# Unread bf16 products on TensorE in the waits of attention and ahead of the first gather of the experts

### Which function is being tuned?

```python
h = _L0_tok_ref(...)
h = h + _L0_attn_ref(_layernorm(h, axis=-1), ...)
h = h + _L0_ffn_ref(_layernorm(h, axis=-1), ...)      # 8 experts, one for each token
h = h + _L1_attn_ref(_layernorm(h, axis=-1), ...)     # 16 heads of 16 features, causal
h = h + _L1_ffn_ref(_layernorm(h, axis=-1), ...)      # 8 experts with a capacity, and a shared one

# attention
q, k, v = proj(Wq), proj(Wk), proj(Wv)                # rope on q and k
scores = jnp.einsum('bhqd,bhkd->bhqk', q, k) / jnp.sqrt(dk)
scores = jnp.where(causal_mask, -jnp.inf, scores)
weights = jax.nn.softmax(scores, axis=-1)
out = jnp.einsum('bhqk,bhkd->bhqd', weights, v)
return jnp.einsum('bsi,oi->bso', out.reshape(b, s, h * dk), Wo)

# an expert
h = jax.nn.gelu(t @ w1[e] + b1[e])
y = h @ w2[e] + b2[e]
```

### Which lines change?

Products are added on TensorE whose results nobody reads: they are written into PSUM banks that the next real product there starts afresh. In attention `idle_products` issues bf16 products of the identity with the mask, 128 x 512 each: 8 ahead of the first batch, 3 after each of the first batch's eight pieces, 2 in every unit after the turn of the maxima, and at the end of a batch's first and last unit 1 and 3 into the output bank, behind a wait for the addition that frees it. In each experts stage 14 products of 128 x 512 follow once the row store has landed and the list of rows is being counted out. No other engine's program changes.

```diff
@@ experts, TensorE @@
+                pe.wait_ge(rows_stored, 16)
+                pe.wait_ge(ids_ready, 1)
+                for _ in range(14):
+                    mm(l_ps[:].rearrange("p q n -> p (q n)"), ones_h[:], slot_h[:, 0:4].rearrange("p t n -> p (t n)"),
+                       start=True, stop=True, skip_group_check=True)
                 turn(0)
                 up(0)
                 turn(1)
@@ attention, TensorE @@
                 pe.wait_ge(loaded, 48)
                 pe.wait_ge(made, 13)
 
+                def idle_products(bank, n):
+
+                    for _ in range(n):
+                        mm(bank, ident_h[:], spread(mask_h[:], 1, 4), start=True, stop=True, skip_group_check=True)
+
+                idle_products(s_ps[:, 0], 8)
+
@@
                 def pieces(b, par):
                     for u in range(8):
                         piece(b, par, u)
+                        idle_products(s_ps[:, 0], 3)
@@ def step(b, par, first, last), in the loop over the 4 units a @@
                         turn_max(b, par, a)
+                        idle_products(s_ps[:, 0], 2)
                         if a:
                             turn_back_after(b, a - 1, b, a)
@@
                         if a == 2 and not first:
                             project(b - 1, 1)
+                        if a in (0, 3):
+                            pe.wait_ge(h_done, upto(b - 1) if a else upto(b - 2))
+                            idle_products(o_ps[:], 3 if a else 1)
```

### What does the profiler show before the change?

How to read it: one execution, slowest core, us unless ns; L and a number is a source line. 1 busy time by engine, 2 the same in 40 slices (tenths; PEclk the granted TensorE clock), 3 DMA queues, 4 the chain that set the end, 5 groups by cost and what they waited for, 6 DMA issues and landing times. The chain is left out here.

```text
span 1223.6 us, 20753 instructions
## 1 busy us (share of the span) xinstructions
PE 955.8 (78%) x7684; PEld 704.0 (58%) x7684; DVE 639.4 (52%) x1202; ACT 447.3 (37%) x791; POOL 185.0 (15%) x265
## 2 busy tenths in 40 slices
PE   1049668864999993899997488888888772999997
PEld 1049646651444442799996244555455441999996
DVE  7976436566999965334431434443434336334331
ACT  1036333336888853232232123333333230332231
POOL 1500000000000000222222212122222101122221
PEclk9569969986999997899999678878898585999999
DMA  1000060000110109111110900000000019011110
GB/s 44 0 1 0 0 220 1 0 0 5 36 69 34 69 35 376 69 40 34 31 33 9 395 18 1 1 1 0 0 0 0 2 62 374 23 35 33 36 30 6
DMA packets 18976, 64.89 MB, mean 53 GB/s; under 512 B 6141, under 2 KB 10495, under 8 KB 13920
## 3 DMA queue, kind: packets, MB, share of 16 engines
q1 hardware_dynamic: 14112, 49.31, 10.7%
q0 software_dynamic: 4512, 10.46, 3.0%
q10 hardware_dynamic: 288, 4.26, 0.8%
HBM read 55.39 MB, written 10.45 MB: 54 GB/s over the span
## 5 line engine op out<-in xcount | busy, mean ns | idle before, releaser
L984 PE MATMUL gatec_s_ps<-gatec_e,gatec_diag 64*64 64x512 f32 x1024 | 119.2, 604 | 22.2 <-DVE gatec_diag L896 22.2
L947 ACT ACTIVATE gatec_e<-gatec_e 128x2048 f32<-128x2048 f32 x64 | 120.1, 1908 | 23.9 <-DVE gatec_e L888 23.4
L1427 ACT ACTIVATE moe1c_hid<-moe1c_h_ps,moe1c_wa 128x128 f32<-128x128 f32 x192 | 54.8, 368 | 141.2 <-PE moe1c_h_ps L1518 141.2
L1427 ACT ACTIVATE moe0c_hid<-moe0c_h_ps,moe0c_wa 128x128 f32<-128x128 f32 x184 | 52.5, 368 | 131.6 <-PE moe0c_h_ps L1518 131.6
L454 PE MATMUL s4b_prod<-s4b_vd,s4b_cw 128*64 128x64 f32 x1024 | 61.0, 227 | 50.0 <-DVE s4b_cw L419 50.0
L1758 DVE TENSOR_REDUCE attn_qk<-attn_s_ps 128x4 f32<-128x512 f32 x64 | 58.4, 954 | 72.4 <-PE attn_s_ps L1935 72.1
L1518 PEld LDWEIGHTS moe1c_h_ps<-moe1c_xt,moe1c_wa 128*128 128x128 f32 x768 | 90.8, 194 | 2.9 <-issue 1.8
L1518 PE MATMUL moe1c_h_ps<-moe1c_xt,moe1c_wa 128*128 128x128 f32 x768 | 91.2, 278 | 1.2 <-DVE moe1c_xt L1372 1.2
L454 PEld LDWEIGHTS s4b_prod<-s4b_vd,s4b_cw 128*64 128x64 f32 x1024 | 60.9, 142 | 50.4 <-ACT s4b_vd L430 50.4
L1518 PEld LDWEIGHTS moe0c_h_ps<-moe0c_xt,moe0c_wa 128*128 128x128 f32 x736 | 87.5, 195 | 2.9 <-issue 1.8
L1518 PE MATMUL moe0c_h_ps<-moe0c_xt,moe0c_wa 128*128 128x128 f32 x736 | 87.9, 279 | 1.2 <-DVE moe0c_xt L1372 1.2
(11 more groups left out here) (425 smaller groups left out, 1588.4 us busy)
## 6 DMA issues: line engine op xcount, KB each, us to landing
tower_w_all<-f_w SPq DMA_DIRECT2D x9, 1028.0 KB, 17.1
moe_w_all<-f_w SPq DMA_DIRECT2D x9, 1024.0 KB, 22.8
moe_w_all<-f_w SPq DMA_DIRECT2D x8, 1028.0 KB, 13.1
room<-f_w SPq DMA_DIRECT2D x8, 1024.0 KB, 4.8
rows<-tower_h ACTq DMA_DIRECT2D x2, 2080.0 KB, 12.8
gate_ab<-a_neg SPq DMA_DIRECT2D x1, 4096.0 KB, 12.9
tower_h<-h_mid SPq DMA_DIRECT2D x1, 1536.0 KB, 8.9
moe_b_all<-f_b SPq DMA_DIRECT2D x1, 1152.0 KB, 6.9
```

What stands on the lines that cost most here:

```text
L947: nc.scalar.activation(part, part, ACT.Exp).then_inc(e_ready, 1)
L984: last = mm(s_ps[par][to, r, cols], lhs[of], rhs[of, cols], start=start, stop=stop)
L1427: nc.scalar.activation(hid[:, par, m], h_ps[par][:, m], gelu, bias=wa[:, par, DC * FF + m:DC * FF + m + 1]).then_inc(hid_ready, 1)
```

### How long did it take before?

| | us |
|---|---|
| time before, median of 3 runs | 1221.87 (1218.36 to 1228.99) |
| the profiled execution, its own time | 1225.76 |
| the profiled execution, span | 1223.6 |
| TensorE (PE) busy in the span | 955.8 |
| its weight loads (PEld), beside the products | 704.0 |
| VectorE (DVE) busy | 639.4 |
| ScalarE (ACT) busy | 447.3 |
| GpSimd (POOL) busy | 185.0 |
| mean granted clock of TensorE | 0.871 |

### What was expected?

The prediction took TensorE to set the pace in attention, busy 202.93 of 240 us. Its terms, 24 + 5 + 2 + 4 - 5 = 30 us gained, gave 1192 us, with a range of 1177 to 1211 us.

### Faster or slower?

The edit saved 2.7% of the run time.

The time went from 1222.3 us (four executions, 1218.4 to 1229.0) to 1188.2 us (four, 1186.9 to 1190.7), a ratio of 0.973 with a 95% interval of 0.970 to 0.976: about 34 us, where 30 were forecast. The spans of the two profiled executions are 1223.6 and 1188.6 us, 35.0 us apart.

The account below looks back on a forecast made before the run.

Parts of the forecast that it names:

- The work at half clock in the steady batches: Attention, window of 240 us: half clock costs 28 us of TensorE's busy time, of which 85%, 24 us, comes back.
- the spill: Attention: added products run over the waits by about 0.15 us at each of 32 units, a cost of 5 us.
- the first batch: Attention, first batch: the added products give 2 us.
- the last stretch: Last 40 us of attention: half clock costs 0.37 of 28.61 us, 11 us, of which half, 5 us, comes back.
- the experts: Both experts stages: first projection starts at full clock, saving 0.35 of 5.67 us, 2 us each, 4 us together.
- The price of the half clock: Attention: loss is busy time times one minus granted clock, 0.14 of 202.93 us, 28 us; 85% returned, 24 us.
- The step on what makes the clock fall: Attention: the clock falls after idle time ending in a 1.16 us wait, not after a 0.46 us wait alone.
- The way to the other side: Attention: products don't hold the clock, losing some 0.4 us at each of 32 units, about 1234 us; slower by over 1%: 0.04.

### Why was the prediction right in sign and near in size?

**The main cause.** TensorE's granted clock no longer falls in attention. In the six batches between the first batch's pieces and the last stretch (the six steady batches) it went from 0.84 to 1.00, and the 216.8 us that they took became 193.6 us; with the first batch's pieces (23.9 to 19.3 us) and the last stretch (77.9 to 70.9 us) that is 34.9 of the 35.0 us between the two traces. What holds the clock is the busy time of the added products, where the idle time was. With all those of attention at 64 in place of 512 columns, the same instructions behind the same waits, the kernel took 1215.5 us, and with the same twelve a batch in one lump in place of the waits, 1236.3 us.

That the forecast of 30 us came within 4 us of the measured 34 is in part luck. The work at half clock in the steady batches was near: 24 us forecast for a window of 240 us, 23.3 us measured in the six batches of 217 us. Four other terms missed, and the misses went both ways: the spill (5 us, measured 1.5), the first batch (2 us, measured 4.7), the last stretch (5 us, measured 7.0) and the experts (4 us, measured at most 0.7).

**The price of the half clock.** The prediction took TensorE's busy time times one minus its granted clock as the loss, 0.14 of 202.93 us, and gave back 85%. Measured over the six steady batches, 0.16 of 184.13 us is 29.5 us, and 23.3 us came back, 79%. Of the missing 6 us only 1.3 are of the kind that the prediction had set against the sum. The Trainium skill, page "TensorE: Matmul & The Clock Gate", section "HAM oscillation — how this bites in real kernels", takes the throttled time times one half as the cold penalty; by that rule an estimate is 0.32 of 216.83 us (a mean clock of 0.84 between 1.00 and 0.50), halved, 34.7 us. This case does not reach it: the six batches gave back 23.3 us, two thirds of it.

**Why not all of it came back.** The prediction charged 5 us for products spilling over the waits, 0.15 us at each of 32 units. That term was too large. At full clock the stretch from the turn of the maxima to the next scores at a batch's end takes 3.94 us in the kernel before, 3.95 us with only the products at the unit ends, and 3.95 us with the pair as well, so these cost nothing. Only the one product at the end of a batch's first unit stands in no wait: it puts the next scores off by 0.22 us (2.13 us after the projection in place of 1.91 us), in every batch but the last, 1.5 us in all and 1.3 us in the six batches.

The larger part of the 6 us is that waits for other engines come out once the products are fast. TensorE was idle for 216.8 - 184.1 = 32.7 us in the six batches before, and is idle for 193.6 - 171.9 = 21.7 us after. The 72 added products take 15.6 us (0.22 us each, from the 0.65 us that three of them take out of one wait). Idle time and added products together are 37.3 us, 4.6 us more than the idle time before. Of these, 1.3 us are the product that stands in no wait, which leaves an estimate of 3.3 us of longer waits. The turn of the maxima in a batch's first unit, for one, waits 0.58 us for VectorE at full clock (at 767.9 us of the trace after) and not at all at half clock (at 781.6 us of the trace before), where the products ahead of it last as long as VectorE needs. The last 1.6 us are that the old products' busy time fell by 27.9 us and not by 29.5 us.

**The first batch's pieces.** Forecast 2 us, for which the prediction gave no working; measured 4.7 us. The first three added products still ran at half clock and took 1.49 us, but the clock was up after the second piece, and from there three took 0.81 us.

**The last stretch.** Forecast 5 us, measured 7.0 us over the 71 us to the end of attention, 6.2 us of it from the last batch's first turn of the maxima on; the clock there is 0.93 and not 1.00. In the last batch no pieces of a next one stand between the units, its waits for the exponentials are up to 1.57 us long, and the clock fell behind the second of them.

**The experts.** Forecast 4 us, measured 0 in the second stage (36.93 us from routing to the first product up both times, 184.6 and 184.7 us from there on) and at most 0.7 us in the first. With these products taken out of both stages the kernel took 1191.8 us (1189.3 to 1194.7) in place of 1188.2 us; the traces put only some 1.2 us of that into the experts stages, and whether the rest is more than scatter stays open. The step that failed is that the first projection would start at full clock and stay there. In the second stage the clock had been brought to 1.00 and held through 4.10 us without work, so that the turn of the rows ran at full clock (0.44 us in place of 0.69 us). It fell as the product up began, and that product took 5.41 us, where it took 5.2 to 6.3 us in the five kernels without these products. In the first stage the added products ended 1.44 us ahead of the turn, and the clock fell within the first microsecond and a half of the product up, which took 5.44 us against 5.71 us. The prediction had the products end before the rows arrive, and gave the idle time behind them no cost.

**The step on what makes the clock fall.** The prediction read it as the idle time ahead of the batch's end, with the wait of 1.16 us as its last part, and held that the fall does not follow a unit with a wait of 0.46 us alone. That is half of it. Filling the ends alone gave 9 of 34 us (1213.0 us), the small waits of 0.46 us alone 17 us (1204.8 us), and either alone left falls in some batches. Partial doses hold in some batches and not in others, and the runs scatter with it: by 15 us in sixteen executions with nothing filled, by 12 us in ten with only the unit ends filled, and by 4 us in four where all are filled. No run here shows a threshold. The Trainium skill, page "TensorE: Matmul & The Clock Gate", section "A second HAM failure mode: psum-queue depth-cycling", has a kernel whose clock oscillates because TensorE idles briefly and often between groups of products; this trace agrees, with falls behind waits of 0.98 to 1.16 us in a stretch that is 85% busy.

**The way to the other side** that the prediction named was products that don't hold the clock and spill at each of 32 units, 1234 us. Twelve products a batch in one place, at the end of its first unit, took 1236.3 us: the clock did not hold, as named, but what they cost beside it was their own length in a place without a wait. That the two numbers are near each other is chance.

### What carries over to other kernels?

Where TensorE sets the pace and its granted clock in a stretch is under 1.00, look for the idle times ahead of each fall and fill them where they stand, each with no more than it holds: in these waits twelve unread products a batch brought 3.8 us, a second dozen cost 0.95 us, and the same dozen in one lump lost all and more. Ahead of an isolated burst of work, a filling that ended 4.1 us before the first gathered rows could be used bought nothing, and one that ended 1.4 us before them at most 0.7 us; whether one that reaches up to the burst helps was not tried. The loss at half clock (the busy time times one minus the granted clock) was more than came back, 29.5 us against 23.3 us here, since waits for other engines come out as the products get faster.

### What did the runs show of the hardware?

The clock fell with no single wait longer than 1.16 us, in a stretch in which TensorE was 85% busy (184.1 of 216.8 us). No single wait decides it. In the kernel before, the clock fell behind a wait of 0.98 us (at 734.6 us) and not behind one of 1.16 us (at 743.0 us). With only the pairs filled, it held behind 1.16 us (at 867.7 us) and fell behind 1.06 us (at 769.5 us). Twelve products in a row, 24 us ahead of the batch's end, did not keep it up there. A clock that had been raised stayed at 1.00 through 4.10 us without work and fell as work began again (second experts stage after the change). A bf16 product of 512 columns with its own weight load costs 0.22 us at full clock (twelve in a row in 2.7 us) and about 0.43 us at half clock (fourteen in 6.1 us).
